# A macaron block on one core: new orders for the opening of every engine

**Trace summary.** One profiled execution on the slowest core, in us unless ns is written; L12 is line 12 of the kernel. 1 busy time (PEld: TensorE's weight loads), 2 busy tenths in 40 slices (PEclk: granted clock), 3 DMA queues, 4 the chain that ended last, 5 costly groups with the idle time before them and its releaser, 6 DMA issues.

```text
span 577.5 us, 13669 instructions
## 1 busy us (share of the span) xinstructions
PE 556.5 (96%) x4364; PEld 528.7 (92%) x4364; DVE 419.9 (73%) x1207; ACT 379.5 (66%) x1013; POOL 373.2 (65%) x410
## 2 busy tenths in 40 slices
PE   7779999999999999999999999999999999899997
PEld 4778999999999999999999999999999999789997
DVE  3686986859867695867867697767868698698533
ACT  4543893479836896379935897368934897479422
POOL 1645562886849775795839875697749877545322
PEclk9897999999999999999999999999999999999999
DMA  7340000250005200160004300070003400000001
GB/s 227 115 132 2 2 1 20 70 151 2 20 18 151 67 18 0 55 182 0 18 18 117 101 17 1 21 200 15 18 18 87 131 0 0 19 1 2 1 1 37
DMA packets 28090, 29.70 MB, mean 51 GB/s; under 512 B 2976, under 2 KB 25888, under 8 KB 28064
## 3 DMA queue, kind: packets, MB, share of 16 engines
q1 hardware_dynamic: 28064, 29.37, 18.3%
HBM read 8.39 MB, written 2.10 MB: 18 GB/s over the span
## 4 chain that ended last, share of the span: by engine, by line
PE 77%; DVE 7%; SPq 5%; issue 4%; ACT 2%; POOL 2%; DMA 2%; POOLq 0%; ACTq 0%; DVEq 0%
PE bank L979 51%; PE bank L988 9%; PE bank L1113 6%; PE bank L1083 5%; SPq L296 3%; PE bank L1108 3%; PE bank L1079 2%; SPq L285 2%; DVE hid L860 1%; DVE q_t L754 1%; ACT hid L602 1%; DMA q_t<-rotated 1%; DMA eye_sb<-in_eye 1%; POOL out_lo L342 1%; DVE qkv_lo L675 1%
## 5 line engine op out<-in xcount | busy, mean ns | idle before, releaser
L427 POOL TENSOR_TENSOR probs<-probs,inv_sum 128x512 f32<-128x512 f32 (+1 forms) x64 | 93.9, 1470 | 54.0 <-DVE inv_sum L828 53.9
L570 ACT ACTIVATE probs<-probs,neg_max 128x128 f32<-128x128 f32 (+1 forms) x256 | 113.2, 450 | 3.9 <-DVE neg_max L818 3.7
L436 POOL TENSOR_TENSOR hid_lo<-hid,hid_hi 128x512 fp32r<-128x512 f32 x64 | 82.8, 1298 | 33.7 <-ACT hid_hi L610 33.0
L979 PE MATMUL bank<-xf_t_hi,gate_hi 128*128 128x256 f32 x256 | 75.1, 293 | 6.9 <-DVE gate_lo L673 3.8
L979 PE MATMUL bank<-down_hi,hid_hi 128*128 128x256 f32 x256 | 72.9, 285 | 1.3 <-POOL hid_lo L436 1.2
L979 PE MATMUL bank<-xf_t_hi,up_hi 128*128 128x256 f32 x256 | 72.9, 285 | 0.0
L979 PE MATMUL bank<-down_hi,hid_lo 128*128 128x256 f32 x256 | 71.8, 280 | 0.0
L979 PE MATMUL bank<-xf_t_hi,up_lo 128*128 128x256 f32 x256 | 71.8, 280 | 0.0
L979 PE MATMUL bank<-down_lo,hid_hi 128*128 128x256 f32 x256 | 71.8, 280 | 0.0
L979 PE MATMUL bank<-xf_t_lo,up_hi 128*128 128x256 f32 x256 | 71.8, 280 | 0.0
L979 PE MATMUL bank<-xf_t_lo,gate_hi 128*128 128x256 f32 x256 | 71.6, 280 | 0.0
(11 more groups left out here) (142 smaller groups left out, 1809.3 us busy)
## 6 DMA issues: line engine op xcount, KB each, us to landing
q_t<-rotated SPq DMA_DIRECT2D x96, 128.0 KB, 2.6
k_t<-rotated_k SPq DMA_DIRECT2D x48, 128.0 KB, 2.6
x_in<-in_x SPq DMA_DIRECT2D x7, 256.0 KB, 2.7
out<-y_out SPq DMA_DIRECT2D x7, 256.0 KB, 2.1
probs<-in_w_qkv SPq DMA_DIRECT2D x4, 384.0 KB, 3.7
probs<-in_w_gate SPq DMA_DIRECT2D x2, 512.0 KB, 6.7
probs<-in_w_up SPq DMA_DIRECT2D x2, 512.0 KB, 7.6
probs<-in_w_down SPq DMA_DIRECT2D x2, 512.0 KB, 4.5
```

The source lines that it names most:

```text
L427: nc.gpsimd.tensor_tensor(part, part, inv_sum[:, slot].unsqueeze(2).broadcast_to([P, GROUP, keys]), ALU.mult).then_inc(p_done, 1)
L436: nc.gpsimd.tensor_tensor(hid_lo[:, slot].rearrange("p c n -> p (c n)"), hid[:, slot], hid_hi[:, slot].rearrange("p c n -> p (c n)").bitca ...
L570: last = nc.scalar.activation(part, part, ACT.Exp, bias=neg_max[:, slot, g:g + 1], scale=-1.0, accum_out=row_sum[:, slot, g:g + 1])
L979: last = nc.tensor.matmul(dst, a[x], b[y], start=start and i == 0, stop=stop and i == 2, skip_group_check=shared)
```

**Starting point.**

| | value |
|---|---|
| median of three runs | 579.7 us |
| the profiled execution's own time | 579.26 us |
| its span in the trace | 577.5 us |
| TensorE busy (share of the span) | 556.5 us (96%) |
| VectorE busy | 419.9 us (73%) |
| ScalarE busy | 379.5 us (66%) |
| GpSimd busy | 373.2 us (65%) |
| mean granted TensorE clock | 0.991 |
| opening: first 97 us, TensorE busy | 85.0 us |
| chain that ended last: share on TensorE | 77% |

**Task.**

```
x = x + 0.5 * ffn(layernorm(x))      # ffn: (silu(x @ w_gate.T) * (x @ w_up.T)) @ w_down.T, hidden size 1024
x = x + attention(layernorm(x))      # 16 query heads, 4 key/value heads of 64, causal, rotary positions,
                                     # row norm scaled by gamma, w_qkv 256 x 1536, w_out 1024 x 256
x = x + 0.5 * ffn(layernorm(x))      # the same ffn weights again
```

**Patch.** The orders of the five engines' lists are rewritten in the opening; the loop and the ending stay. ScalarE normalises batch 0 before it splits piece 0, and splits pieces 0 to 3 all before the first `tanh`. VectorE makes `x_lo` before its first split and splits pieces 0 to 3 all before the first `gate_product`; the splits of qkv pieces (6 to 9) are spread out, and `unit_shift` comes after both products of pair 4. GpSimd runs `hidden_lo` of pair 4 between the powers of the attention's norm and the split of piece 10, and splits piece 11 after the row additions. TensorE runs gate and up of all four pairs before the first `down`, its fixed waits for weights become waits in the jobs that need them, and its six warming products come in one go, the wait for the identity matrix moving into the first transposition. The identity is loaded ahead of the weights, the second batch's rows and gamma after piece 4, and the qkv pieces come column half by column half. In the attention part of the opening the jobs are interleaved differently. The set of jobs is the same.

```diff
@@ -233,7 +233,7 @@
         pieces = [piece(w, dst, (every, every, h)) for h in halves for w, dst in ((w_gate, gate_w), (w_up, up_w))]
         pieces += [piece(w_down, down_w, (every, h, every)) for h in chunk_halves]
         pieces += [piece(w_qkv, qkv_w, (every, slice(k, k + 1), slice(i, i + width)), k)
-                   for k in range(KC) for i in (0, width)]
+                   for i in (0, width) for k in range(KC)]
         pieces += [piece(w_out, out_w, (every, h, every)) for h in chunk_halves]
         W_GATE_UP, W_QKV, W_ALL = 4, 6 + 2 * KC, len(pieces)
 
@@ -260,13 +260,12 @@
                 return array[bass.ds(m, 1)].rearrange("o (t p) d -> p (o t) d", p=P)
 
             sp.dma_start(x2[:], rows(x, 0)).then_inc(x0_loaded, 16)
+            sp.dma_start(eye_sb[:], eye).then_inc(eye_in, 16)
             for i, (src, _, _) in enumerate(pieces):
                 if i >= 4:
                     sp.wait_ge(*lo_done(i - 4))
                 sp.dma_start(stage(i), src).then_inc(w_in[i % 4], 16)
-                if i == 0:
-                    sp.dma_start(eye_sb[:], eye).then_inc(eye_in, 16)
-                if i == W_GATE_UP - 1:
+                if i == 4:
                     sp.dma_start(gamma_sb[:], gamma).then_inc(gamma_in, 16)
                     sp.dma_start(x_in[:], rows(x, 1)).then_inc(x_loaded, 16)
                 if i == W_QKV - 1:
@@ -451,12 +450,12 @@
 
             c["T0"] = -1
 
-            powers(), hidden_lo(), split_lo(4), powers(), split_lo(5), hidden_lo(), hidden_lo(), hidden_lo()
-            powers(True), split_lo(10), split_lo(11), row_add("opening", 0, 0), row_add("opening", 0, 1)
-            row_add("opening", 0, 2), row_add("opening", 1, 0), row_add("opening", 1, 1), hidden_lo(), hidden_lo()
+            powers(), hidden_lo(), split_lo(4), hidden_lo(), split_lo(5), powers(), hidden_lo(), hidden_lo()
+            powers(True), hidden_lo(), split_lo(10), row_add("opening", 0, 0), row_add("opening", 0, 1)
+            row_add("opening", 0, 2), row_add("opening", 1, 0), row_add("opening", 1, 1), split_lo(11), hidden_lo()
             pool.wait_ge(x_sent, turn.at(x_sent, 16))
-            row_add("opening", 1, 2), normalise(), normalise(), normalise(), normalise(), normalise(), hidden_lo()
-            normalise(), normalise(), hidden_lo(), normalise(), powers(True)
+            row_add("opening", 1, 2), normalise(), normalise(), normalise(), normalise(), hidden_lo(), normalise()
+            normalise(), hidden_lo(), normalise(), normalise(), powers(True)
 
             c["T"] += TRANSPOSES["opening"]
             c["OT"] += JOBS["OT"]
@@ -613,14 +612,14 @@
 
             c["T0"], c["D"] = -1, 1
 
-            split_hi(0), normal_rows(x2), x_hi(xf_t), split_hi(1), split_hi(2), tanh(), split_hi(3), hidden_hi()
-            tanh(), split_hi(4), tanh(), hidden_hi(), split_hi(5), normal_rows(x_in), split_hi(6), split_hi(7)
-            tanh(), hidden_hi(), hidden_hi(), x_hi(xf_t), split_hi(8), split_hi(9), tanh(), split_hi(10), keep_x1()
-            normal_rows(x1_next, True), tanh(), x_hi(xa_t), split_hi(11), q_hi(0, 0), hidden_hi(), q_hi(0, 1)
-            hidden_hi(), k_hi(0), q_hi(1, 1), tanh(), q_hi(1, 0), exps(), exps(), k_hi(1), exps(), hidden_hi()
-            p_hi(0, 0), p_hi(1, 0), exps(), exps(), outputs_hi(), p_hi(2, 0), exps(), p_hi(3, 0), p_hi(4, 1), tanh()
-            exps(), p_hi(4, 0), outputs_hi(), hidden_hi(), p_hi(5, 1), p_hi(5, 0), exps(), p_hi(6, 1), p_hi(6, 0)
-            outputs_hi(), p_hi(7, 0), p_hi(7, 1), normal_rows(x1_next, True), outputs_hi(), x_hi(xa_t)
+            normal_rows(x2), split_hi(0), x_hi(xf_t), split_hi(1), split_hi(2), split_hi(3), tanh(), hidden_hi()
+            tanh(), split_hi(4), tanh(), hidden_hi(), split_hi(5), tanh(), split_hi(6), split_hi(7), hidden_hi()
+            normal_rows(x_in), hidden_hi(), split_hi(8), x_hi(xf_t), split_hi(9), tanh(), split_hi(10), keep_x1()
+            normal_rows(x1_next, True), hidden_hi(), x_hi(xa_t), tanh(), hidden_hi(), q_hi(0, 0), q_hi(0, 1)
+            split_hi(11), k_hi(0), q_hi(1, 1), q_hi(1, 0), exps(), tanh(), exps(), k_hi(1), exps(), p_hi(0, 0)
+            exps(), p_hi(1, 0), hidden_hi(), exps(), p_hi(2, 0), exps(), outputs_hi(), p_hi(3, 0), tanh(), exps()
+            p_hi(4, 1), p_hi(4, 0), hidden_hi(), outputs_hi(), p_hi(5, 1), p_hi(5, 0), exps(), p_hi(6, 1)
+            p_hi(6, 0), outputs_hi(), p_hi(7, 0), p_hi(7, 1), normal_rows(x1_next, True), outputs_hi(), x_hi(xa_t)
 
             c["Y"] += NT
             c["D"] += 1
@@ -902,21 +901,21 @@
             c["T0"] = -1
 
             dve.wait_ge(x0_loaded, turn.at(x0_loaded, 16))
-            statistics(x2), split_lo(0), x_lo(xf_t), split_lo(1), gate_product(), up_product(), gate_product()
-            up_product(), split_lo(2), first_statistics(), split_lo(3), gate_product(), up_product(), split_lo(6)
-            split_lo(7), gate_product(), up_product(), x_lo(xf_t), split_lo(8), split_lo(9)
-            ffn_residual(x1_next, x2), attention_statistics(), gate_product(), unit_shift(), up_product()
-            gate_product(), x_lo(xa_t), up_product()
+            statistics(x2), x_lo(xf_t), split_lo(0), split_lo(1), split_lo(2), split_lo(3), gate_product()
+            up_product(), gate_product(), up_product(), gate_product(), up_product(), first_statistics()
+            gate_product(), split_lo(6), up_product(), x_lo(xf_t), split_lo(7), ffn_residual(x1_next, x2)
+            attention_statistics(), gate_product(), up_product(), unit_shift(), split_lo(8), split_lo(9), x_lo(xa_t)
+            gate_product(), up_product()
             dve.wait_ge(rope_in, turn.at(rope_in, 32))
             dve.wait_ge(x_sent, turn.at(x_sent, 16))
             row_products(0, 0), row_products(0, 1), row_products(0, 2), row_products(1, 0), q_lo(0, 0)
             row_products(1, 1), q_lo(0, 1), k_lo(0), row_products(1, 2), mask_max(0), mask_max(1), q_lo(1, 1)
-            mask_max(0), mask_max(1), gate_product(), q_lo(1, 0), mask_max(0), inverse(), mask_max(1), inverse()
-            up_product(), k_lo(1), inverse(), mask_max(0), mask_max(1), p_lo(0, 0), mask_max(0), p_lo(1, 0)
-            mask_max(1), mask_max(0), inverse(), mask_max(1), inverse(), outputs_lo(), p_lo(2, 0), mask_max(0)
-            mask_max(1), inverse(), p_lo(3, 0), p_lo(4, 1), gate_product(), mask_max(0), up_product(), mask_max(1)
-            p_lo(4, 0), inverse(), outputs_lo(), p_lo(5, 1), p_lo(5, 0), inverse(), p_lo(6, 1), p_lo(6, 0)
-            outputs_lo(), ffn_residual(x1_next, x_in), attention_statistics(), p_lo(7, 0), p_lo(7, 1), unit_shift()
+            mask_max(0), mask_max(1), inverse(), q_lo(1, 0), mask_max(0), inverse(), mask_max(1), k_lo(1)
+            mask_max(0), gate_product(), mask_max(1), inverse(), p_lo(0, 0), up_product(), inverse(), mask_max(0)
+            mask_max(1), mask_max(0), p_lo(1, 0), inverse(), mask_max(1), mask_max(0), p_lo(2, 0), mask_max(1)
+            outputs_lo(), inverse(), gate_product(), p_lo(3, 0), up_product(), inverse(), p_lo(4, 1), p_lo(4, 0)
+            mask_max(0), mask_max(1), outputs_lo(), p_lo(5, 1), p_lo(5, 0), ffn_residual(x1_next, x_in), inverse()
+            attention_statistics(), p_lo(6, 1), p_lo(6, 0), outputs_lo(), p_lo(7, 0), p_lo(7, 1), unit_shift()
             attention_residual(x2, 0), outputs_lo(), x_lo(xa_t), attention_residual(x2, 1)
 
 
@@ -993,6 +992,8 @@
             def x_transposes(use):
 
                 pe.wait_ge(xn_ready, turn.at(xn_ready, c["LN"] + 1))
+                if c["LN"] == 0:
+                    pe.wait_ge(eye_in, turn.at(eye_in, 16))
                 transposes([xn[:, t, k * P:k * P + P] for k in range(KC) for t in range(NT)])
                 c["LN"] += 1
                 c[use] = c["T"]
...
@@ -1136,12 +1141,21 @@
                                        [x[:, k] for x in xf_t], k == 0, k == KC - 1)
                 return last
 
+            def weight(i):
+
+                semaphore, count = lo_done(i)
+                pe.wait_ge(semaphore, turn.at(semaphore, count))
+
             def gate():
                 pe.wait_ge(t_lo, turn.at(t_lo, c["ff"]))
+                if c["F"] < PAIRS and c["F"] % 2 == 0:
+                    weight(c["F"])
                 pe.wait_ge(gate_used, turn.at(gate_used, c["F"]))
                 hidden_product(gate_w, G_BANK).then_inc(g_ready, 1)
 
             def up():
+                if c["F"] < PAIRS and c["F"] % 2 == 0:
+                    weight(c["F"] + 1)
                 pe.wait_ge(mul_done, turn.at(mul_done, c["F"]))
                 hidden_product(up_w, U_BANK).then_inc(u_ready, 1)
                 c["F"] += 1
@@ -1149,6 +1163,8 @@
             def down():
                 p, slot = c["DN"] % PAIRS, c["DN"] % 2
                 pe.wait_ge(h_lo, turn.at(h_lo, c["DN"] + 1))
+                if c["DN"] < PAIRS and c["DN"] % 2 == 0:
+                    weight(W_GATE_UP + c["DN"] // 2)
                 ends = c["DN"] // PAIRS == 2 * BATCH - 1
```

(42 more changed lines are left out.)

**Outcome.** The edit saved 1.3% of the run time.

| | before | after |
|---|---|---|
| median | 579.98 us (5 runs, 578.04 to 580.93) | 572.65 us (5 runs, 571.38 to 573.0) |
| ratio to before, 95% interval | | 0.9871 [0.9847, 0.9895] |
| span of the profiled execution | 577.5 us | 569.6 us |
| mean granted TensorE clock | 0.991 | 0.997 |

The kernel is 7.3 us faster. The profiled execution of the kernel after is the fastest of its five (571.38 us), so differences of single traces come out somewhat larger than those of the medians. First the waits of TensorE from 0 to 110 us in the kernel after (total us, times, longest us), which answer to the earlier trace rows.

The account below looks back on a forecast made before the run. TensorE was taken to bound the kernel nearly everywhere, with gains only in the first 50 us: 9.3 us won less 3.3 given back is 6.0, plus about 1 makes 7.0 us, so 572.7 us; range 569.0 to 577.5 us.

Parts of the forecast that it names:

- two waits of TensorE and the clock behind them: First 50 us: 3.8 us wait, 1.8 of the 3.2 us wait, 1.4 and 2.3 us of clock; 9.3 us won.
- the clock behind the first: Clock of 0.83 in one window of the first 50 us: a busy TensorE lost about 1.4 us there.
- a later first gate and a wait before the second: Before the first two gates: four splits of 1.23 us cost 0.7 us, then a new wait of about 1.5 us.
- the attention half: Attention half of the opening: same work for a full TensorE, so nothing won or lost.
- the second wait: TensorE's 3.2 us for the attention's normalised rows; 1.4 us left once GpSimd's output-weight split comes after the shift.
- the first wait: TensorE's 3.8 us for the second gate piece's low half, reached after two pairs' products; the change removes it.
- a slower way: First 20 us and attention's transpositions: idle time spread, clock falls, TensorE waits for VectorE; about 584 us; slower 0.05.
- about 1.1 us is left where the second batch's rows are normalised late: Second batch's late normalised rows: about 1.1 us, counted among the 3.3 us given back.
- earlier loads of the qkv pieces and shorter queues on ScalarE: Loads of qkv pieces and ScalarE's queues: should add about 1 us of gain.

Follow-up runs that it names:

- before, GpSimd held back once: Kernel before plus one wait: GpSimd starts its two output-weight splits only after VectorE has set the attention's shift; 576.41 us, ratio 0.9938.

**Why the prediction was right.**

The forecast was 572.7 us and the kernel takes 572.65 us. The way was right: two waits of TensorE and the clock behind them were put at 9.3 us, and the traces bear this out (3.7 and 2.2 us for the waits, 2.5 us for the clock behind the second; the clock behind the first was put at 1.4 us and not taken apart). That the sum fits to 0.1 us is luck, since errors among the small terms cancelled: 2.2 us were charged for a later first gate and a wait before the second where 1.2 us came, in another way, nothing was charged for the attention half, which cost 0.8 us, and 1 us was put down as a gain without a row to work it out from.

**The main cause.** Twice in the old opening a VectorE operation with both inputs in SBUF, on whose result TensorE was waiting, stood still while GpSimd split a weight piece (2.3 us each time): the low half of the second gate piece (3.02 us instead of 1.2) and the first shift operation of the attention's norm (2.32 us instead of 0.15). These delays made 1.8 of a TensorE wait of 3.8 us and 2.2 of one of 3.2 us, and the granted clock fell behind both waits (0.83 and 0.66 in the windows). The new orders let neither pair meet. With nothing but two added waits that hold GpSimd back, the old kernel went from 579.9 to 574.55 us, 5.3 of the 7.3 us. In the new kernel, moving GpSimd's one job back cost 3.8 us (576.45 us; 3.5 us by the ratios), and moving VectorE's two splits back into GpSimd's way cost 4.7 us (577.33 us; 5.6 us by the ratios).

**That the second wait shrinks because the split of the output weights comes after the shift: right.** The wait fell from 3.2 to 1.1 us (forecast 1.4) and the clock between 40 and 50 us stayed at 1.00, where it was 0.66. The Trainium skill, "SBUF — State Buffer", section "Who interferes with whom", gives the rule: a VectorE instruction with two SBUF inputs contends with a GpSimd instruction that reads SBUF, the ports that the two share are an exclusive lock, and the order of issue decides which of them is blocked. The traces agree with that rule: in the two meetings above GpSimd's record begins first (18.02 against 18.43 us, 39.61 against 39.67 us), and VectorE's ends only after it. The same section says that a VectorE instruction with at most one SBUF input, outside the performance modes that use both port pairs, does not contend; here too the trace agrees: while GpSimd's split ran from 40.04 to 42.45 us in the new kernel, VectorE's gate and up products, with one input in PSUM, took 0.68 and 0.69 us as elsewhere.

**That the first wait was there because VectorE reached the gate split only after the products of two pairs: half of the cause.** The list's order is what put the split there, but 1.8 of the 3.8 us were the meeting with GpSimd. With every VectorE job in its old place and only GpSimd held back, the split took 1.22 us and the wait was 1.9 us. The forecast saw this mechanism for the shift and did not look at the length of the gate split, 3.02 us, in the same trace.

**That four splits ahead of the first product put the first gate 0.7 us later and a new wait of 1.5 us before the second: the step that failed.** The first gate was not later: it began at 11.53 us against 11.59 us, and at 11.5 to 12.9 us in the new kernel and three variants of it against 11.6 to 14.1 us in the old one and three of its variants, because the rows of the first batch were also normalised earlier (their transpositions began at 8.34 us against 9.53 us). Of the four splits, the last three cost nothing, since they ended at 14.84 us, before the first tanh ended at 14.98 us, and no wait stands before the second gate. The first split did cost something: it now ran behind `x_lo`, from 10.22 to 11.43 us, and the first gate waited for it, so that TensorE stood idle for 2.6 us instead of 1.5. Its clock fell behind that (0.81 from 12 to 20 us), from the first gate to the first up product it took 2.6 us instead of 1.5, and the second gate came 1.2 us later. The forecast had named this as a slower way, in which the idle time is spread over the first 20 us and the clock falls there, but had no such term in its sum; the 2.2 us charged for the splits happened to cover it.

**That about 1.1 us is left where the second batch's rows are normalised late: right,** 1.2 us.

**That earlier loads of the qkv pieces and shorter queues on ScalarE add about 1 us: worked out from no row, and not measured by itself.** What the traces show is that a wait of TensorE for one of GpSimd's low halves, 0.5 us before the last down of the first batch, is gone. The rest of this term stays open.

**That the attention half holds the same work, so nothing is won or lost there: off by 0.8 us.** From the first rotary product to the last residual of the opening it takes 49.0 us in the old kernel and in each of three variants of it, however early they got there, and 49.8 us in the new kernel and 49.7 to 49.8 us in three variants of that. The new interleaving itself costs 0.8 us: TensorE waits 0.7, 0.5 and 0.3 us there, where the old had one wait of 0.6 us. Which pair of jobs does it was not tried.

| first rotary product to last residual, us | start | end | length |
|---|---|---|---|
| kernel before | 50.36 | 99.36 | 49.00 |
| before, GpSimd held back once | 48.35 | 97.38 | 49.03 |
| before, GpSimd held back twice | 45.27 | 94.29 | 49.02 |
| before, TensorE kept busy in its wait | 49.93 | 98.93 | 49.00 |
| kernel after | 42.18 | 91.97 | 49.79 |
| after, output weights' split moved back | 47.20 | 96.98 | 49.78 |
| after, up piece moved back | 43.61 | 93.39 | 49.78 |
| after, both pieces moved back | 47.82 | 97.52 | 49.70 |

**The early place of the second up piece**, ahead of the first tanh and the first gate product, shows no worth: with that piece alone put back the kernel took 573.22 us, 0.6 us more with overlapping intervals, and its trace loses nothing up to the first rotary product. What pays is that the gate piece is done before GpSimd begins on the down pieces: with the gate piece's split put back as well the kernel took 577.33 us.

**What stays open.** The old kernel with two waits takes 1.9 us more than the new one (0.9902 [0.9876, 0.9928] against 0.9871 [0.9847, 0.9895]). In their profiled executions (574.97 and 571.38 us) the first rotary product comes 3.1 us later in the old one, 0.6 us of that already at the first gate, and the attention half gives 0.8 us back. That part goes with the order in front as a whole (gates and ups of all four pairs ahead of the first down, earlier loads) and was not taken apart. One candidate is a third meeting, of VectorE's first two qkv splits with GpSimd's low half of the hidden rows: the pair of splits took 2.89 us in the old kernel and 3.14 us with the two waits added, where a pair undisturbed takes 1.94 us, and the new kernel does not have it. No run removed it alone. How much of each gain is the clock is open as well, since its falls differ in length between executions of one kernel.

**What to carry to other kernels.**

When one operation of a form takes far longer than others of that form (3.02 against 1.2 us, 2.32 against 0.15 us), look at what GpSimd was doing at that moment before blaming the queue: moving GpSimd's job, or a single wait, can be the whole remedy. Price a TensorE wait together with the clock behind it (here 2.2 us of delay cost 3.5 to 3.8 us in the medians, with intervals that reach down to 2.4 and 1.5 us), and keep long GpSimd jobs out of the short serial chains, such as a norm's statistics, that TensorE waits for.

**What the runs showed of the hardware that was not expected.**

An operation on 128x2 numbers was held up until GpSimd's instruction ended, just as a split of 128x1024 numbers was. It works the other way as well: in the kernel before, GpSimd's first operation of the second norm's powers, on 128x4 numbers, took 1.09 us while VectorE's split of the up piece ran from 22.31 to 23.50 us, and 0.20 us at 38.14 us, beside no such split:

```profile
22.31 1.19 DVE L673 TENSOR_TENSOR up_lo<-probs,up_hi 128x1024 fp32r<-128x1024 f32 x1
...
22.47 1.09 POOL L359 TENSOR_TENSOR power_in<-mean_var,eps_row 128x4 f32<-128x4 f32 x1 [2.10 <-DVE mean_var L695]
...
38.14 0.20 POOL L359 TENSOR_TENSOR power_in<-mean_var,eps_row 128x4 f32<-128x4 f32 x1 [3.67 <-DVE mean_var L695]
```

And TensorE's clock is lost by less idle time than the two waits of over 3 us suggested: it fell from 2.4 to 1.2 GHz (the granted clock's two levels; a gate product of 256 columns took 0.28 us at the one and 0.41 us at the other, by the profile's modelled ends) behind an idle time of 2.6 us before the first gate in the kernel after, and behind a wait of 1.9 us in the old kernel with two waits added (0.83 from 20 to 30 us), but not behind the 1.5 us before the first gate in the kernel before nor behind the 1.1 us before the attention's transpositions. And how long it stays low differs between executions of one kernel: behind the same wait of 3.7 to 3.8 us it was 0.83 from 20 to 30 us in the kernel before and 0.66 in the variant whose only change, throwaway products in the second wait, came later, and the old kernel's mean clock ran from 0.988 to 0.997 over 26 executions.
